# Attention probabilities transposed in two half-height tiles, with their low part used last

**Profiler page.** The page is one execution under the profiler, slowest core; times in us unless marked ns, Lnnn a source line. Parts: engine busy times, 40 slices in busy tenths (PEclk is TensorE's granted clock), DMA queues, the critical chain, the costliest instruction groups (busy, mean ns, idle before and its releaser), DMA issues.

```text
span 1772.2 us, 51766 instructions
## 1 busy us (share of the span) xinstructions
PE 1747.7 (99%) x17328; PEld 1612.9 (91%) x17328; DVE 1547.2 (87%) x2558; ACT 1217.9 (69%) x2396; POOL 713.6 (40%) x568
## 2 busy tenths in 40 slices
PE   8999999999999999999999999999999999999999
PEld 7778999999999999999999999999999999999888
DVE  7999888888888888888888888888888988888975
ACT  6767777676767777676767767676767777676732
POOL 2423434444343434444343434434343434434343
PEclk9999999999999999999999999999999999999999
DMA  5111121212111121212112121212112121212111
GB/s 149 38 43 48 58 69 52 73 47 73 48 60 62 57 67 52 73 47 75 44 56 67 57 67 51 74 47 69 50 57 67 55 70 47 78 47 66 56 63 42
DMA packets 62336, 107.23 MB, mean 61 GB/s; under 512 B 8528, under 2 KB 42320, under 8 KB 62288
## 3 DMA queue, kind: packets, MB, share of 16 engines
q1 hardware_dynamic: 62144, 106.56, 19.3%
q10 hardware_dynamic: 144, 0.02, 0.0%
HBM read 80.86 MB, written 25.69 MB: 60 GB/s over the span
## 4 chain that ended last, share of the span: by engine, by line
PE 92%; DVE 6%; issue 1%; ACT 0%; POOL 0%; DVEq 0%; POOLq 0%; ACTq 0%
PE ps_mlp L388 12%; PE ps_mlp L390 12%; PE ps_mlp L389 12%; PE ps_s L447 11%; PE ps_z L510 10%; PE ps_z L480 9%; PE ps_s L388 6%; PE ps_z L462 5%; PE ps_z L512 5%; PE ps_s L390 5%; PE ps_s L389 5%; DVE z_parts L996 1%; DVE score L958 1%; DVE score L949 1%; DVE row_max L954 1%
## 5 line engine op out<-in xcount | busy, mean ns | idle before, releaser
L1186 POOL TENSOR_TENSOR x_lo<-xs,x_hi 128x448 fp32r<-128x448 f32 x112 | 134.4, 1200 | 486.6 <-DVE x_hi L943 477.1
L755 ACT ACTIVATE z_parts<-ps_z 128x448 fp32r<-128x448 f32 x448 | 207.5, 550 | 137.2 <-PE ps_z L480 135.1
L719 ACT ACTIVATE u<-ps_s,u_bias 128x448 f32<-128x448 f32 x442 | 268.9, 651 | 22.6 <-PE ps_s L390 22.6
L996 DVE TENSOR_TENSOR z_parts<-ps_z,z_parts 128x448 fp32r<-128x448 f32 x448 | 247.6, 615 | 0.0
L1191 POOL TENSOR_TENSOR xt_lo<-xt,xt_hi 128x512 fp32r<-128x512 f32 x112 | 186.0, 1662 | 145.8 <-ACT xt_hi L731 145.8
L510 PE MATMUL ps_z<-z_parts,o_hi 128*128 128x448 f32 x896 | 220.7, 368 | 5.6 <-DVE z_parts L996 5.6
L447 PEld LDWEIGHTS ps_s<-xs,u 128*56 128x56 f32 x7168 | 194.3, 132 | 18.2 <-issue 17.1
L447 PE MATMUL ps_s<-xs,u 128*56 128x56 f32 x7168 | 208.9, 216 | 0.7 <-ACT u L719 0.7
L779 ACT ACTIVATE ay<-ps_z,o_bias 128x112 f32 (+1 forms) x232 | 93.6, 470 | 139.5 <-PE ps_z L512 138.1
L510 PEld LDWEIGHTS ps_z<-z_parts,o_hi 128*128 128x128 f32 x896 | 167.2, 188 | 22.4 <-issue 9.1
L800 ACT ACTIVATE hid<-ps_mlp,cols 128x448 f32<-128x448 f32 x212 | 133.6, 631 | 71.3 <-PE ps_mlp L390 71.3
(11 more groups left out here) (161 smaller groups left out, 4619.1 us busy)
## 6 DMA issues: line engine op xcount, KB each, us to landing
xs<-xseq SPq DMA_DIRECT2D x112, 224.0 KB, 2.7
xt<-xtok SPq DMA_DIRECT2D x224, 112.0 KB
out<-net SPq DMA_DIRECT2D x106, 224.0 KB, 2.0
x_tail<-xtail SPq DMA_DIRECT2D x52, 448.0 KB, 3.5
out<-u SPq DMA_DIRECT2D x6, 224.0 KB, 1.9
xs<-xtail SPq DMA_DIRECT2D x2, 448.0 KB, 3.5
xt<-xtail SPq DMA_DIRECT2D x2, 448.0 KB, 3.8
ay<-wq SPq DMA_DIRECT2D x2, 256.0 KB, 4.0
```

Source lines behind the costliest of these rows:

```text
L719: nc.scalar.activation(u[:, :, h, :], bank[:, 0:BLK].rearrange("p (s i) -> p s i", i=L), ACT.Identity, bias=u_bias[:, br, h:h + 1]).then_i ...
L755: nc.scalar.activation(weighed(z_hi, buf, 2 * hs + kk, sq), weighed_ps(kk, sq), ACT.Copy).then_inc(made, 1)
L996: nc.vector.tensor_tensor(weighed(z_lo, buf, 2 * hs + kk, sq), weighed_ps(kk, sq), weighed(z_hi, buf, 2 * hs + kk, sq).bitcast(F32), ALU.s ...
```

**Old kernel.**

| What | us |
|---|---|
| Median of three runs (lowest, highest) | 1774.22 (1773.5, 1775.78) |
| The profiled execution, its span | 1774.05, 1772.2 |
| TensorE busy | 1747.7 (99%) |
| VectorE busy | 1547.2 (87%) |
| ScalarE busy | 1217.9 (69%) |
| GpSimd busy | 713.6 (40%) |
| Share of TensorE and VectorE in the chain that ended last | 92%, 6% |
| TensorE's granted clock | 0.999 of full speed |

**Computes.**

```python
def _mha(x, qw, qb, kw, kb, vw, vb, pw, pb, rel):
    q, k, v = (_conv1x1(w, b, x).transpose(0, 2, 1, 3).reshape(Bx, Hx, NH, HD, Wx) for w, b in ...)
    att = jnp.einsum('bhndi,bhndj->bhnij', q, k) * HD ** (-0.5)
    att = jax.nn.softmax(att + bias[None, None], axis=-1)
    out = jnp.einsum('bhnij,bhndj->bhnid', att, v)
    out = out.reshape(Bx, Hx, Wx, NH * HD).transpose(0, 3, 1, 2)
    return _conv1x1(pw, pb, out) + x
...
ax, ay = jnp.split(x, 2, axis=1)
ax = _mha(ax, ...)
ay = _mha(ay.transpose(0, 1, 3, 2), ...).transpose(0, 1, 3, 2)
net = _conv1x1(cp_w, cp_b, jnp.concatenate([ax, ay], axis=1)) * ls1[None] + x
h = jax.nn.gelu(_conv1x1(m1_w, m1_b, net), approximate=False)
return _conv1x1(m2_w, m2_b, h) * ls2[None] + net
```

**Change tried.** Each transpose of 120 partitions (two heads at once) becomes two of 56 partitions, one for each head, in turn from the lower and the upper half of the array and into two different PSUM banks; there are 16 per step where there were 8. A bank now holds one head of each pair, 8 x 56 columns without gaps, and the two evictions take a head each. `pt_hi` and `pt_lo` become one tensor each in place of two. In weighing, the product with `pt_lo` comes third in place of second; all of `pt_hi` is waited for at the start, all of `pt_lo` ahead of the first such product. Ahead of the loop, the first output bias is summed and evicted sooner, into another bank, and two VectorE operations change places.

```diff
-        pt_hi = [sb(f"pt{k}_hi", [P, 2, NH * L], F32R) for k in range(2)]
-        pt_lo = [sb(f"pt{k}_lo", [P, 2, NH * L], F32R) for k in range(2)]
+        pt_hi = sb("pt_hi", [P, 2, 2, NH * L], F32R)
+        pt_lo = sb("pt_lo", [P, 2, 2, NH * L], F32R)
...
         def probs_of(ps):
-            by_head = ps[:, :].rearrange("p (n r) -> p n r", r=PAD)[:, :, 0:L]
-            return by_head.rearrange("p n (i m) -> p n m i", m=NH)
+            return ps[:, 0:QW].rearrange("p (n i m) -> p n m i", n=8, m=NH)
+
+        def parity(part, h):
+            return part[:, :, :, :].rearrange("p k a (g h c) -> p (k a g) h c", g=2, h=2)[:, :, h].rearrange(
+                "p n (m i) -> p n m i", m=NH)
...
-                for kk in range(2):
-                    for n in range(4):
-                        pair, hp = n // 2, n % 2
-                        first = 8 * hp + 4 * kk + 2 * pair
-                        last = nc.tensor.transpose(ps_pt[kk][:, n * P:n * P + QR],
-                                                   prob[:, first:first + 2, :].rearrange("p s j -> p (s j)"),
-                                                   ident[0:QR, 0:QR])
-                    last.then_inc(pt_done, 1)
+                pe.sem_inc(turned, 1)
+                last = [None, None]
+                for n in range(8):
+                    first = 8 * (n % 2) + 2 * (n // 2)
+                    for h in range(2):
+                        rows = slice(PAD * h, PAD * h + L)
+                        last[h] = nc.tensor.transpose(ps_pt[h][:, n * L:(n + 1) * L],
+                                                      prob[rows, first:first + 2, :].rearrange("p s j -> p (s j)"),
+                                                      ident[rows, rows])
+                for h in range(2):
+                    last[h].then_inc(pt_done, 1)
 
             def weigh(s, hs):
                 pe.wait_ge(xthi_made, s + 1)
                 pe.wait_ge(xtlo_made, s + 1)
+                pe.wait_ge(pthi_made, 2 * s + 2)
                 for kk in range(2):
-                    pe.wait_ge(pthi_made, 2 * s + kk + 1)
-                    pe.wait_ge(ptlo_made, 2 * s + kk + 1)
                     if kk == 0 and known(s):
                         pe.wait_ge(o_out, 4 * s)
+                    elif kk == 0:
+                        pe.wait_ge(olo_prep, NH)
                     for pair in range(2):
-                        for n, (x_part, p_part) in enumerate(((xt_lo, pt_hi), (xt_hi, pt_lo), (xt_hi, pt_hi))):
+                        for n, (x_part, p_part) in enumerate(((xt_lo, pt_hi), (xt_hi, pt_hi), (xt_hi, pt_lo))):
+                            if (kk, pair, n) == (0, 0, 2):
+                                pe.wait_ge(ptlo_made, 2 * s + 2)
...
+            pe.wait_ge(olo_prep, 1)
+            output_bias(br0, ps_mlp[0])
             for h in range(2, NH):
                 pe.wait_ge(u_out, NH + h - 1)
                 output_weight(br0, h, ps_ow[h])
-            pe.wait_ge(u_out, NH + 3)
-            output_bias(br0, ps_z[2])
...
             def probs_hi(s):
-                for kk in range(2):
-                    act.wait_ge(pt_done, 2 * s + kk + 1)
+                for h in range(2):
+                    act.wait_ge(pt_done, 2 * s + h + 1)
                     if known(s):
-                        act.wait_ge(z_done, 2 * s + kk - 1)
-                    nc.scalar.activation(pt_hi[kk][:, :, :].rearrange("p a (h m i) -> p (a h) m i", m=NH, i=LQ),
-                                         probs_of(ps_pt[kk]), ACT.Copy).then_inc(pthi_made, 1)
+                        act.wait_ge(z_done, 2 * s)
+                    nc.scalar.activation(parity(pt_hi, h), probs_of(ps_pt[h]), ACT.Copy).then_inc(pthi_made, 1)
...
             def probs_lo(s):
-                for kk in range(2):
-                    dve.wait_ge(pthi_made, 2 * s + kk + 1)
+                for h in range(2):
+                    dve.wait_ge(pthi_made, 2 * s + h + 1)
                     if known(s):
-                        dve.wait_ge(z_done, 2 * s + kk - 1)
...
             columns_hi(0, 0)
+            query_weights_lo(0, BR0, ps_z[0])
             columns_hi(0, 1)
-            query_weights_lo(0, BR0, ps_z[0])
```

More of the change, by code:

```diff
@@ L179, in axial_block_kernel @@
         prob_made = sem("prob_made")
+        turned = sem("turned")
         pt_done = sem("pt_done")
@@ L425, in second_branch @@
                     pe.wait_ge(olo_prep, NH)
+                    pe.wait_ge(obias_prep, 1)
                     query_weights(1, b, ps_mlp[0])
@@ L480, in weigh @@
                                 last = mm(to[:, :, pair, :], x_part[at, hs, 2 * kk + pair, :],
-                                          p_part[kk][at, pair, :].rearrange("p (n i) -> p n i", i=LQ),
+                                          p_part[at, kk, pair, :].rearrange("p (n i) -> p n i", i=LQ),
                                           start=(n == 0), stop=(n == 2))
@@ L650, in _ @@
                 output_weight(br0, h, ps_ow[h])
-            pe.wait_ge(u_out, NH + 3)
-            output_bias(br0, ps_z[2])
             pe.wait_ge(pads_zeroed, 2)
-            pe.wait_ge(obias_prep, 1)
             pe.wait_ge(u_out, 2 * NH)
@@ L982, in probs_lo @@
             def probs_lo(s):
-                for kk in range(2):
-                    dve.wait_ge(pthi_made, 2 * s + kk + 1)
+                for h in range(2):
+                    dve.wait_ge(pthi_made, 2 * s + h + 1)
                     if known(s):
-                        dve.wait_ge(z_done, 2 * s + kk - 1)
[L987 to L990, removed]
+                        dve.wait_ge(z_done, 2 * s)
+                    nc.vector.tensor_tensor(parity(pt_lo, h), probs_of(ps_pt[h]), parity(pt_hi, h).bitcast(F32),
+                                            ALU.subtract).then_inc(ptlo_made, 1)
             def weighed_lo(s, hs, buf):
@@ L1138, in _ @@
             softmax_b(0)
-            output_bias_out(0, BR0, ps_z[2])
             for n in range(1, NH):
                 output_weight_lo(n, BR0, n, ps_ow[n])
+            output_bias_out(0, BR0, ps_mlp[0])
             probs_lo(0)
```

**After the run.** Change in run time: -0.42%.

| Kernel | median us (lowest to highest) | ratio to the kernel before, 95% interval |
|---|---|---|
| before | 1775.74 (1773.5 to 1777.26) | |
| changed | 1767.68 (1766.14 to 1770.64) | 0.9958 (0.9948 to 0.9968) |

The row before has six executions; the three known ahead of the prediction had a median of 1774.22 us. The changed kernel is faster by 8.06 us, 0.42% by the ratio. The interval excludes 1, the direction is the forecast one, and the size is about half of the forecast 15 us. The profiled execution's span fell from 1772.2 to 1764.3 us, at a granted clock of 1.0 of full speed. TensorE stays the busiest engine.

What follows compares the result with a forecast made beforehand. TensorE was taken to bound the kernel; its stream would be 0.27 us shorter in each of 112 steps, kept in half of them: 56 x 0.27 = 15 us, giving 1759 us, range 1741 to 1786.

Steps and rivals of the forecast that it cites:

- What bounds the kernel: Whole kernel: TensorE bounds it, busy for 1747.7 of 1772.2 us and waiting almost nowhere.
- The cost of a transpose: TensorE's transposes in each step: sixteen halves at 0.028 us take 0.45 us in place of 0.82.
- One more switch of the array's shape: TensorE's stream in each step: one added switch costs 0.1 us, the size of gaps between unlike products.
- Room in x steps: Third pair of weighing products, steps projecting x: low parts end 0.43 us before it starts, so 0.27 us is kept.
- About nothing is left: Third pair of weighing products, steps projecting y: low parts end at 946.40, pair starts at 946.37; gain becomes a wait.
- The strongest way to the other side: Half-height transpose pairs take 102 ns, bound by 128-column loads: nothing saved, switch costs 11 us, 1785 us; chance of slower 0.29.
- The earlier bias: Start of the kernel: the bias concerns one wait of 0.4 us there.

**Why the prediction was wrong in its size.**

The forecast was 15 us faster by a saving in the steps that project x and none in those that project y; 8.06 us were measured (1767.68 against 1775.74). The mechanism was right: TensorE's stream was shortened by transposes side by side, and the new wait for `pt_lo`, the low parts of the probabilities, took the saving of the y steps back. Two terms of the sum were mis-sized, what the transposes save and what is left in y steps, and one was left out.

**The main cause.** Transposes of half height that alternate between the halves of the array keep both halves at work at the same time. That shortens the stretch from the transposes to the scores from 0.91 to 0.63 us in every step. With the same sixteen transposes one head after the other that stretch is 0.94 us and the kernel takes 1789.77 us, against 1767.68 in alternation and 1775.7 before. The new wait for both low parts lengthens the weighing products of the two kinds of y step by 0.17 and 0.38 us in each round of the loop, which repeats two x steps and two y steps. With the low parts needed two pairs later and all else as in the changed kernel, it took 1756.9 us: of the 18.8 us by which that kernel is faster than the one before, the changed one loses more than half in that wait.

**What bounds the kernel: right.** TensorE was busy 99% of the time before and is 98% after.

**The cost of a transpose: too low, the first mis-sized term.** It was likened to a score product, 28 ns, and the eight old ones to 0.82 us, a saving of 0.37 us. The stretch fell by 0.28 us. A transpose takes 31 ns in alternation, which is 0.05 us more over sixteen, and the second pair comes 0.11 us after the first where the later ones are 0.06 apart, which is the rest.

**One more switch of the array's shape, put at 0.1 us: its size was right.** From the start of the projection's last four products to the transposes 0.44 us passed before and 0.53 now, with the same four products in between, so 0.09 us. The Trainium skill, page TensorEngine Tiling (Array Packing), section Key Properties, says that changing the tiling mode drains the engine; the trace agrees in that a switch costs time, 0.09 us at this place. The change also puts a semaphore increment of TensorE (`turned`) ahead of the transposes, and no run has the new transposes without it. But where scores of full height are followed by weighing products of half height, with no increment between, the second pair also comes 0.10 us late (0.21 us in place of 0.11), in the kernel before too. The net saving of a step is 0.28 - 0.09 = 0.19 us and not 0.27. Over 56 x steps that would be 10.6 us where 15 were forecast.

**Room in x steps: right.** The low parts ended at 909.68 us and the pair that needs them started at 909.96, unheld, and both kinds of x step shrank by 0.19 to 0.20 us.

**"About nothing is left" in y steps: wrong in size, the second mis-sized term.** The steps did not come out even but 0.01 and 0.22 us longer, 0.23 us a round and 23 x 0.23 = 5.3 us in the loop. The forecast read one y step for both kinds. The first had 0.16 us of room before the change and came out nearly even; the second had none: its low parts ended at 946.40, and the pair that now needs them had started at 946.37. The release comes 0.05 us behind the end of the low parts. And a wait in the middle of the pairs costs 0.10 us beyond its length, as the pair after it comes 0.21 us later in place of 0.11. The kernel before with only the new order of products shows both: that one step grew by 0.22 us (0.20 of it in weighing), the others did not, and the kernel took 1780.66 us, ratio 1.0024 (1.0014 to 1.0034).

**Steps outside the loop: left out.** The forecast counted all y steps as lost. In the first 14 steps, x and y, 3.5 us were won, 0.25 us a step, which pays for part of the two errors above. One of these steps alone won 0.64 us, as a wait of 0.5 us ahead of its scores was gone; the kernel before with only the changes ahead of the loop has no such wait either. How much of the 3.5 us is due to the transposes is therefore open.

**The strongest way to the other side: it did not happen.** The fear was that the loads of 128 columns hold a pair of transposes at 102 ns. A pair takes 62 ns. Within one half of the array a transpose follows after 62 ns in either order, its load of 128 columns included. The Trainium skill, page TensorE: Matmul & The Clock Gate, section LDWEIGHTS (loading the stationary operand), puts a load at its columns / 1.2 ns, an estimate of 107 ns here. The trace has 139 ns for one load, and the next load of the same half starts 62 ns later, so the measured distance decides against 107 ns as the pace of these transposes.

**The earlier bias: no effect shown.** With only the changes ahead of the loop, one execution took 1774.55 us, as the kernel before, and the start's 1.0 us of lead had gone by the loop.

**What to carry to other kernels.**

Splitting a product that fills the array's rows into two of half height pays if the two halves of the array work at the same time. Here half the height and half the columns made a transpose cheaper, 62 ns against 103, but not twice as cheap, and in one half after the other sixteen took as long as the eight full ones. Before an order is changed, note for each kind of step when the operand is ready and when it is first read: one step read for all hides the one with no room. If an engine that bounds the kernel must wait, put what needs nothing ahead of the wait; moving two pairs of products here gave 10.8 us, more than the change itself.

**What the hardware showed that was not expected.**

- A wait amid a row of short products costs more than its length: the pair after it came 0.21 us later where 0.11 is usual, in the changed kernel (940.73 to 940.94) and in the one with only the new order (950.80 to 951.01). The trace shows where the 0.10 us goes. Unheld, the weights of this pair are loaded from 0.11 us ahead of its products (first row, an x step, products at 909.96). Held, the load starts with the products (second row, products at 940.73), and these last 0.37 us in place of 0.27. The first pair after the scores behaves likewise (940.14 to 940.34).

```profile
909.85 0.19 PEld L494 LDWEIGHTS ps_z<-pt_lo,xt_hi 56*128 56x128 f32 x2
940.73 0.19 PEld L494 LDWEIGHTS ps_z<-pt_lo,xt_hi 56*128 56x128 f32 x2 [0.30 <-DVE pt_lo L999]
```

- Transposes of 56 rows follow each other after 62 ns in one half of the array, 128-column loads included, and the two halves run side by side: 31 ns for each in alternation. The old ones of 120 rows and 120 columns took 103 ns.
- The view of waits puts only 7.4 us on the low parts, in 24 steps, the longer waits of the second y steps for the most part; the first y step's wait is seen only by the distance of neighbours in the timeline. Its row for the changed kernel (waiting instruction and what it waited for: us in total, times, longest us):

```profile
PEld ps_z L494 <- DVE pt_lo L999: 7.4, 24, 0.4
```
